# Layer 0 scan: one input product in four made by GpSimd from an SBUF copy of B's row

### What is the reference?

```python
h = _layernorm(x, axis=-1) * (1 + ca) + sa
x = x + ga * _L0_attn_ref(h, ...)          # the mixer below

x = jnp.clip(silu(conv(x)), 0, 1)
x_dbl = jnp.einsum('bld,ed->ble', x, W_x)
dt, Bm, Cm = split(x_dbl)                  # 8, 16, 16
dt = jnp.clip(jax.nn.softplus(...), 0.0001, 20.0)
A = jnp.exp(A_log)

def step(h, inp):
    u_t, dt_t, B_t, C_t = inp
    dA = jnp.exp(-dt_t[..., None] * A)
    h = dA * h + (dt_t * u_t)[..., None] * B_t[:, None, :]
    y = jnp.einsum('bdn,bn->bd', h, C_t)
    return (h, y)
h0 = jnp.zeros((b, D_INNER, D_STATE), dtype=x.dtype)
_, ys = jax.lax.scan(step, h0, xs)
```

### What does the change do?

GpSimd makes the input product of the last step of each group (e=1, hf=1), 32 in all, into a two-slot SBUF buffer `gin`, from `dtu` and a copy of B's row in SBUF; VectorE scans that step from `gin` instead of from PSUM. The row of B for that step goes through bank 3 and is copied to `brows` by ScalarE, as a third row beside the two of C. The other three steps of a group keep their banks and their products on VectorE, and TensorE may now write a bank of B's row when the step four earlier has been scanned. `brows` and `gin` lie in a part of `xp` that is free by then. One semaphore (`negA_exp`) is folded into another.

```diff
+        free = xp[:].rearrange("p e b n -> p (e b n)")
+        cs = free[:, 0:2 * S].rearrange("p (z n) -> p z n", z=2)
+        brows = free[:, 2 * S:2 * S + 2 * CH].rearrange("p (z n) -> p z n", z=2)
+        gin = free[:, 2 * S + 2 * CH:2 * S + 4 * CH].rearrange("p (z n) -> p z n", z=2)
...
+        ROW3 = 3
+        def by_gpsimd(q):
+            return q % per_n == per_n - 1
+
+        def nth(q):
+            return (per_n - 1) * (q // per_n) + q % per_n
...
         def tensor_scan():
...
-            def c_row(k, hf):
+            def c_row(k, i):
                 b, n = divmod(k, DS)
+                row, hf = (DS + n, i) if i < CPB else (n, CPB - 1)
...
-                pe.matmul(ps[:, 3, :], sel[:, DS + n, :], bc3[:, b * S + hf * CH:b * S + (hf + 1) * CH],
+                pe.matmul(ps[:, 3, :], sel[:, row, :], bc3[:, b * S + hf * CH:b * S + (hf + 1) * CH],
                           start=True, stop=True).then_inc(crow_mm, 1)
-                return crow, 2 * k + hf + 1
+                return crow, ROW3 * k + i + 1
 
             def b_row(q):
...
-                if q >= NB_:
-                    pe.wait_ge(scanned, q - NB_ + 1)
-                pe.matmul(ps[:, q % NB_, :], sel[:, n, :], bc3[:, b * S + hf * CH:b * S + (hf + 1) * CH],
+                if q >= per_n:
+                    pe.wait_ge(scanned, q - per_n + 1)
+                pe.matmul(ps[:, nth(q) % NB_, :], sel[:, n, :], bc3[:, b * S + hf * CH:b * S + (hf + 1) * CH],
                           start=True, stop=True).then_inc(brow, 1)
...
-                if q + 2 < NQ:
+                if q + 2 < NQ and not by_gpsimd(q + 2):
                     b_row(q + 2)
                 k, r = divmod(q, per_n)
-                if r < CPB and k + 1 < B * DS:
+                if r < ROW3 and k + 1 < B * DS:
                     bank3 = c_row(k + 1, r)
...
         def vector_scan():
             def multiply(q):
...
-                dv.tensor_tensor(ps[:, q % NB_, :], dtu[:, e, t0:t0 + CH], ps[:, q % NB_, :],
-                                 ALU.mult).then_inc(inputs, 1)
+                dv.tensor_tensor(bank, dtu[:, e, t0:t0 + CH], bank, ALU.mult).then_inc(inputs, 1)
...
-                if q + 1 < NQ:
+                if q + 1 < NQ and not by_gpsimd(q + 1):
                     multiply(q + 1)
                 if q < NQ:
                     b, n, e, hf = steps[q]
-                    dv.wait_ge(inputs, q + 1)
+                    k = q // per_n
+                    if by_gpsimd(q):
+                        dv.wait_ge(gp_inputs, k + 1)
+                        src = gin[:, k % 2, :]
+                    else:
+                        dv.wait_ge(inputs, nth(q) + 1)
+                        src = ps[:, nth(q) % NB_, :]
...
-                    dv.tensor_tensor_scan(hs[:, q % SL, :], dA[:, q % SL, :], ps[:, q % NB_, :],
+                    dv.tensor_tensor_scan(hs[:, q % SL, :], dA[:, q % SL, :], src,
                                           hs[:, (q - 1) % SL, CH - 1:CH] if hf else 0.0,
                                           ALU.mult, ALU.add).then_inc(scanned, 1)
...
         def scalar():
...
-            def c_row(k, hf):
-                ac.wait_ge(crow_mm, 2 * k + hf + 1)
-                if k >= 2:
-                    ac.wait_ge(times_c, (k - 1) * per_n)
-                ac.activation(cs[:, k % 2, hf * CH:(hf + 1) * CH], ps[:, 3, :], ACT.Copy).then_inc(crow, 1)
+            def c_row(k, i):
+                ac.wait_ge(crow_mm, ROW3 * k + i + 1)
+                if i < CPB:
+                    if k >= 2:
+                        ac.wait_ge(times_c, (k - 1) * per_n)
+                    dst = cs[:, k % 2, i * CH:(i + 1) * CH]
+                else:
+                    if k >= 2:
+                        ac.wait_ge(gp_inputs, k - 1)
+                    dst = brows[:, k % 2, :]
+                ac.activation(dst, ps[:, 3, :], ACT.Copy).then_inc(crow, 1)
...
         def gpsimd():
...
+            def multiply(k):
+                b, n, e, hf = steps[k * per_n + per_n - 1]
+                t0 = b * S + hf * CH
+                gp.wait_ge(crow, ROW3 * (k + 1))
+                gp.wait_ge(rows_step, ROWS * (b + 1))
+                if k >= 2:
+                    gp.wait_ge(scanned, (k - 1) * per_n)
+                gp.tensor_tensor(gin[:, k % 2, :], dtu[:, e, t0:t0 + CH], brows[:, k % 2, :],
+                                 ALU.mult).then_inc(gp_inputs, 1)
+
+            multiply(0)
             for q, (b, n, e, hf) in enumerate(steps):
...
                 gp.tensor_tensor(gs[:, q % SL, :], hs[:, q % SL, :], cs[:, k % 2, hf * CH:(hf + 1) * CH],
                                  ALU.mult).then_inc(times_c, 1)
+                if by_gpsimd(q) and k + 1 < B * DS:
+                    multiply(k + 1)
```

More of the change, by code:

```diff
@@ L359, in layer0_mixer @@
         gs = sb("gs", [P, SL, CH], ctx=ctx)
-        cs = xp[:].rearrange("p e b n -> p (e b n)")[:, 0:2 * S].rearrange("p (z n) -> p z n", z=2)
+        free = xp[:].rearrange("p e b n -> p (e b n)")
+        cs = free[:, 0:2 * S].rearrange("p (z n) -> p z n", z=2)
+        brows = free[:, 2 * S:2 * S + 2 * CH].rearrange("p (z n) -> p z n", z=2)
+        gin = free[:, 2 * S + 2 * CH:2 * S + 4 * CH].rearrange("p (z n) -> p z n", z=2)
         xz_mm, xz_x, xz_z = sem("xz_mm"), sem("xz_x"), sem("xz_z")
-        negA_exp, gz_min, l0_const = sem("negA_exp"), sem("gz_min"), sem("l0_const")
+        gz_min, l0_const, gp_inputs = sem("gz_min"), sem("l0_const"), sem("gp_inputs")
         conv, silu, u_ready = sem("conv"), sem("silu"), sem("u_ready")
@@ L444, in b_row @@
                 pe.wait_ge(rows_step, ROWS * b + BC3)
-                if q >= NB_:
-                    pe.wait_ge(scanned, q - NB_ + 1)
-                pe.matmul(ps[:, q % NB_, :], sel[:, n, :], bc3[:, b * S + hf * CH:b * S + (hf + 1) * CH],
+                if q >= per_n:
+                    pe.wait_ge(scanned, q - per_n + 1)
+                pe.matmul(ps[:, nth(q) % NB_, :], sel[:, n, :], bc3[:, b * S + hf * CH:b * S + (hf + 1) * CH],
                           start=True, stop=True).then_inc(brow, 1)
             y_start(0)
-            bank3 = c_row(0, 0)
-            bank3 = c_row(0, 1)
+            for i in range(ROW3):
+                bank3 = c_row(0, i)
             b_row(0)
@@ L547, in multiply @@
                 t0 = b * S + hf * CH
-                dv.wait_ge(brow, q + 1)
+                bank = ps[:, nth(q) % NB_, :]
+                dv.wait_ge(brow, nth(q) + 1)
                 dv.wait_ge(rows_step, ROWS * (b + 1))
-                dv.tensor_tensor(ps[:, q % NB_, :], dtu[:, e, t0:t0 + CH], ps[:, q % NB_, :],
-                                 ALU.mult).then_inc(inputs, 1)
+                dv.tensor_tensor(bank, dtu[:, e, t0:t0 + CH], bank, ALU.mult).then_inc(inputs, 1)
             vector_rows(0)
@@ L602, in scalar @@
             ac.wait_ge(*ld["l0"])
-            ac.activation(negA[:], alog[:], ACT.Exp).then_inc(negA_exp, 1)
+            ac.activation(negA[:], alog[:], ACT.Exp).then_inc(*a_step.up())
             for k in range(ET * NCH, 2 * ET * NCH):
@@ L629, in decay @@
                               scale=negA[:, e, n:n + 1]).then_inc(decayed, 1)
-            def c_row(k, hf):
-                ac.wait_ge(crow_mm, 2 * k + hf + 1)
-                if k >= 2:
-                    ac.wait_ge(times_c, (k - 1) * per_n)
-                ac.activation(cs[:, k % 2, hf * CH:(hf + 1) * CH], ps[:, 3, :], ACT.Copy).then_inc(crow, 1)
-            c_row(0, 0)
-            c_row(0, 1)
+            def c_row(k, i):
[9 more added lines that the diff above has]
+                ac.activation(dst, ps[:, 3, :], ACT.Copy).then_inc(crow, 1)
+            for i in range(ROW3):
+                c_row(0, i)
             ac.wait_ge(l0_const, NEGA)
@@ L655, in gpsimd @@
             gp.tensor_copy(sel[:], w["c_l0_sel"][:].unsqueeze(2).to_broadcast([96, 2 * DS, P])).then_inc(l0_const, 1)
-            gp.wait_ge(negA_exp, 1)
+            gp.wait_ge(*a_step.now())
             gp.tensor_scalar(negA[:], negA[:], -1.0, None, ALU.mult).then_inc(l0_const, 1)
@@ L666, in gpsimd @@
                 gp.wait_ge(scanned, q + 1)
-                gp.wait_ge(crow, 2 * k + hf + 1)
+                gp.wait_ge(crow, ROW3 * k + hf + 1)
                 if q >= SL:
```

### Where does the old version spend its time?

How to read it: one execution, slowest core, us unless ns; L and a number is a source line. 1 busy time by engine, 2 the same in 40 slices (tenths; PEclk the granted TensorE clock), 3 DMA queues, 4 the chain that set the end, 5 groups by cost and what they waited for, 6 DMA issues and landing times.

```text
span 1427.0 us, 17656 instructions
## 1 busy us (share of the span) xinstructions
PE 951.9 (67%) x5085; PEld 562.6 (39%) x5085; DVE 991.7 (69%) x1765; ACT 528.0 (37%) x1051; POOL 602.5 (42%) x565
## 2 busy tenths in 40 slices
PE   5456777777356685679999998758883630247672
PEld 4112222322223454333334443548883310247672
DVE  7899999999868827667777773364334999962223
ACT  2145454455011234404666667434442100122222
POOL 4334675677510032510111111135554769435563
PEclk9668899999756788857999999769997655658887
DMA  7000000000000020231211210231112000011113
GB/s 259 0 0 1 0 1 1 0 1 1 0 0 1 1 118 1 66 89 35 36 35 37 43 26 2 88 137 38 38 37 65 0 0 0 0 40 38 38 37 100
DMA packets 29437, 50.29 MB, mean 35 GB/s; under 512 B 8354, under 2 KB 16048, under 8 KB 28322
## 3 DMA queue, kind: packets, MB, share of 16 engines
q1 hardware_dynamic: 23202, 37.79, 9.4%
q0 software_dynamic: 4992, 9.28, 2.5%
q10 hardware_dynamic: 1152, 2.10, 0.4%
HBM read 38.50 MB, written 13.50 MB: 36 GB/s over the span
## 4 chain that ended last, share of the span: by engine, by line
PE 35%; DVE 30%; issue 17%; another core or an unknown queue 5%; ACT 5%; POOL 4%; DMA 3%; DVEq 1%; SPq 0%; ACTq 0%; POOLq 0%
PE ps L1492 5%; PE ps L1477 5%; PE ps L1429 4%; PE ps L2330 4%; DVE ps L550 3%; PE ps L2339 3%; DVE sb_hs L568 2%; DVE sb_u L506 2%; DVE sb_xn L165 2%; DVE sb_l_mxp L1606 2%; DVE sb_stats L142 1%; PE ps L851 1%; PE ps L1433 1%; PE ps L868 1%
## 5 line engine op out<-in xcount | busy, mean ns | idle before, releaser
L1606 DVE TENSOR_REDUCE sb_l_mxp<-ps 128x2 f32<-128x1024 f32 (+3 forms) x152 | 173.8, 1166 | 58.8 <-PE ps L1429 56.4
L670 POOL TENSOR_TENSOR sb_gs<-sb_hs,sb_xp 128x512 f32<-128x512 f32 x128 | 163.1, 1276 | 112.6 <-DVE sb_hs L568 112.6
L1549 ACT ACTIVATE sb_l_pT<-ps 128x512 f32<-128x512 f32 (+3 forms) x256 | 113.3, 506 | 92.2 <-PE ps L1477 89.6
L465 PE MATMUL ps<-sb_gs,sb_ident 128*128 128x512 f32 x256 | 134.7, 608 | 0.9 <-POOL sb_gs L670 0.9
L2330 PE MATMUL ps<-sb_f_xT,sb_f_shared 128*128 128x128 f32 x936 | 126.0, 288 | 0.0
L2339 PE MATMUL ps<-sb_sw_f_out,sb_f_hid 128*128 x624 | 92.6, 295 | 48.1 <-DVE sb_f_yb L2381 31.8
L2330 PEld LDWEIGHTS ps<-sb_f_xT,sb_f_shared 128*128 128x128 f32 x936 | 119.8, 205 | 0.0
L2395 POOL DMA_INDIRECT moe_y<-sb_f_yb,sb_f_rowi x78 | 78.8, 1011 | 88.0 <-DVE sb_f_yb L2381 73.0
L2339 PEld LDWEIGHTS ps<-sb_sw_f_out,sb_f_hid 128*128 128x128 f32 x624 | 82.5, 205 | 54.5 <-issue 54.5
L628 ACT ACTIVATE sb_dA<-sb_dt,sb_negA 128x512 f32<-128x512 f32 x128 | 88.0, 714 | 25.1 <-DVE sb_hs L568 25.1
L2390 POOL DMA_INDIRECT sb_f_inq<-moe_h,sb_f_toki x78 | 76.8, 985 | 39.5 <-issue 23.2
(11 more groups left out here) (369 smaller groups left out, 2055.8 us busy)
## 6 DMA issues: line engine op xcount, KB each, us to landing
sb_sw_f_in<-w_f_in SPq DMA_DIRECT2D x2, 2048.0 KB, 10.1
sb_sw_f_out<-w_f_out SPq DMA_DIRECT2D x2, 2048.0 KB, 12.9
sb_l_qk<-spill SPq DMA_DIRECT2D x18, 192.0 KB
sb_l_qk<-spill SPq DMA_DIRECT2D x54, 64.0 KB
spill<-sb_l_parts SPq DMA_DIRECT2D x12, 256.0 KB, 4.0
moe_y<-c_f_zero SPq DMA_DIRECT2D x1, 2048.0 KB, 9.4
sb_sw_f_up<-w_f_up SPq DMA_DIRECT2D x1, 2048.0 KB, 12.1
moe_h<-sb_f_rows SPq DMA_DIRECT2D x8, 256.0 KB, 4.4
```

Of the source, the lines that this page charges most:

```text
L465: pe.matmul(ps[:, 4 + e * CPB + hf, :], ident[:], gs[:, p % SL, :], start=False, stop=n == DS - 1).then_inc(acc, 1)
L670: gp.tensor_tensor(gs[:, q % SL, :], hs[:, q % SL, :], cs[:, k % 2, hf * CH:(hf + 1) * CH], ALU.mult).then_inc(times_c, 1)
L1549: ac.activation(pT[e % 3][:, h, 0:width], ps[:, 4 + n_bank % 3, 0:width], ACT.Exp, scale=L2_SCALE).then_inc(exped, 1)
L1606: dv.tensor_reduce(dst, src, AX_X, ALU.max).then_inc(max_out, 1)
```

### How fast was the old version?

| | |
|---|---|
| median of 3 runs | 1431.06 us (1429.67 to 1431.89) |
| profiled execution | 1428.34 us, span 1427.0 us |
| VectorE busy over the span | 991.7 us (69%) |
| GpSimd busy over the span | 602.5 us (42%) |
| VectorE in the stretch 172 to 196 us, in the scan | 24.00 of 24.00 us |
| GpSimd in that stretch | 17.45 us |
| TensorE in that stretch, granted clock | 18.82 us, 1.00 |
| ScalarE in that stretch | 11.81 us |

### What did the forecast say?

GpSimd was to become the bound: 6.1 us of products plus 1.13 for the scan, with losses say 7.33 us a group against 6.96. The 0.37 us times 32 groups made 12 us, so 1443 us, range 1431 to 1453.

### What happened to the run time?

Slower: a run takes 1.2% more time than it did.

The kernel after takes 1449.59 us (median of 10 runs, 1440.11 to 1460.05) against 1431.48 us for the kernel before (10 runs, 1429.02 to 1438.46). The ratio is 1.0117 with a 95% interval of 1.0084 to 1.015: slower, by 12 to 21 us. The profiled execution of after has a span of 1447.9 us, 20.9 more than that of before. From the first scan to the end of the last the stage lasts 260.9 us (116.68 to 377.62) where it lasted 245.5 (115.87 to 361.34).

A forecast was written before the change was run, and what follows sets the result against it.

The forecast's parts named there:

- What bounds the stage: Scan stage: VectorE never rests and takes 6.96 us per group of four steps; GpSimd has 5.1 us and otherwise waits.
- What is taken away: VectorE in the scan: one product in four removed, 0.59 us a group, leaving 6.37 us for VectorE alone.
- What GpSimd gains in work: GpSimd in the scan: a fifth product a group, five at 1.22 us distance, 6.1 us, which alone would still fit.
- The exclusion: Fourth scan, reading dA and gin from SBUF, and GpSimd's SBUF reads exclude each other, costing GpSimd about 1.13 us a group.
- the open step: Carrying the exclusion, seen for products behind the scan stage, over to scans, for which no profile row showed it.
- The size: Scan group: GpSimd becomes the bound at an estimated 7.33 us instead of 6.96, 0.37 us more in each of 32 groups.
- 1.13 for the scan: GpSimd's loss per group to the fourth scan: its 1.27 us less 0.14 us of overlap hidden.
- 0.1 for losses: Estimated allowance per group for phases in which VectorE waits for GpSimd, taking 7.23 us to 7.33.
- the case without the exclusion: Scan takes no part in the exclusion; VectorE bounds the group at 6.37 to 6.5 us, kernel 1415 us; chance of faster 0.16.

### Why was the prediction right?

The main cause of the slowdown is the place of one operand. A scan of VectorE that reads both tensors from SBUF does not run beside a GpSimd product that reads SBUF: the one that starts second is held until the other ends. In the kernel after, the fourth scan of every group (decay and GpSimd's product `gin`, both in SBUF) took 2.08 us on average instead of 1.27, and the group 7.35 us instead of 6.96. With that one operand read from PSUM and all else left, the fourth scan took 1.26 us, the group 6.36, and the kernel 1417.0 us beside 1426.2 for the kernel before on that chip. (There it scanned the product of another step: the work is the same, the result is not, so this is a measurement and no kernel to use.)

- **What bounds the stage.** The prediction read from back-to-back VectorE rows that VectorE bounds the scan at 6.96 us a group, and that GpSimd, at 5.1 us, waits for it. Right.
- **What is taken away.** It took 0.59 us for the dropped product, the distance from its start to the start of its scan, and not its 0.67 us of busy time: 6.37 us a group for VectorE alone. The kernel with the fourth scan from PSUM ran at 6.36.
- **What GpSimd gains in work.** Five products at 1.22 us of distance were to take 6.1 us and to fit alone. They took 6.18 from the start of the first to the end of the last. With the fifth product made and not used, the group stayed at 6.96 us; the kernel was 0.2 to 0.8% slower.
- **The exclusion.** It was read from rows behind the scan stage, a VectorE product and the GpSimd products beside it, which lengthened each other, and carried over to scans. That was the open step, and it held: with GpSimd's work unchanged and only VectorE's fourth product written to SBUF and scanned from there, the scan took 1.92 us and the kernel 1.45% more (0.94 to 1.96%), with 7.62 us a group. The Trainium skill, SBUF — State Buffer, section "Who interferes with whom", names a VectorE instruction with two SBUF inputs and a GpSimd instruction that reads SBUF as such a pair; these runs agree, for a scan too.
- **The size.** The sum put a group at 7.33 us (6.1 for GpSimd, 1.13 for the scan, 0.1 for losses), and it took 7.35 (6.18, 1.09 and 0.08). The forecast had the scan holding GpSimd up in the middle of its products. In the ordinary group it is the other way: the scan starts second, waits about a microsecond for the GpSimd product under way, and then GpSimd idles 1.16 us, because its next product needs this very scan. Both orders cost about the same: in the last group of the stage the scan started first, and the GpSimd product took 2.18 us instead of 1.27, 1.06 of them after the scan's end. So the exclusion was forecast rightly and its order was not. That the group came out within 0.02 us is partly luck: the 0.1 for losses was a round allowance.
- **What the sum left out.** It charged 0.37 us to 32 groups, 12 us in all, for a time of 1443. That is the lower end of what was measured: the median was 1449.6, and the ratio's interval stands for 12 to 21 us. The ordinary groups gave 10.3 us. GpSimd's four small instructions in the middle of the second sequence were not in the sum: the two groups around them grew by 3.3 us, and with the four moved behind the scan they took 14.7 us instead of 17.2 in the one execution traced, so 2.5 us are theirs. They make GpSimd late, TensorE waits for it, and TensorE's next row of B reaches VectorE after 3.4 us of idle time. Two intervals in which VectorE does other work grew by 1.3 and 1.0 us (the first by 0.95 with the fifth product made and not used, the second by 0.02), and the first scan came 0.8 us later (it varies between 115.0 and 117.2 us over the six traces); no run tried what in them it was.
- **What stays open.** Of the 20.9 us between the two profiled spans, 16.3 lie ahead of the end of the last scan. The rest lies in 1064 to 1073 us behind the scan, which the change does not touch and which took different times in each of the six traces; the kernel before alone spread over 9 us.

The way to a gain was there. The forecast gave 1415 us, 16 below the kernel before, for the case without the exclusion; with the scan's input in PSUM the kernel was 0.7% faster (0.4 to 1.0), about 10 us, and its last scan ended 13.4 us earlier. The change as made doesn't get it because GpSimd's product lies in SBUF; no run tried another place for it, or another order of GpSimd's work.

### What carries over to other kernels?

When work moves from VectorE to GpSimd through an SBUF buffer, look at what VectorE then reads: a consumer with both tensor inputs in SBUF and a GpSimd instruction that reads SBUF add up instead of overlapping (here 6.18 us of products and 1.09 of scan). Cost such a pair as a sum on both engines, and compare that sum, with every other instruction of GpSimd in it, to the old bound. The profile shows the loss as a longer busy instruction with no idle time before it, so compare the mean of the same operation by its operands' memories, not the idle columns.

### What did the runs show of the hardware?

The held scan ends 1.08 to 1.09 us after GpSimd's product, although it takes 1.27 us alone, so 0.18 to 0.19 us of it are hidden behind the wait. A start value that is read from SBUF does not count as the second tensor: scans with decay from SBUF, start value from SBUF and input from PSUM took 1266 ns on average beside GpSimd's products.

Small GpSimd instructions take part in the exclusion too. A 128x4 instruction started 0.17 us after a scan from SBUF (293.39 and 293.22) took 1.13 us and ended 0.03 us after it. With the scan's input in PSUM the same instruction, 0.16 us after the start of such a scan, took 0.23 us:

```profile
273.29 1.27 DVE L588 TENSOR_TENSOR_SCAN sb_hs<-sb_dA,sb_hs,ps 128x512 f32<-128x512 f32 x1
273.45 0.23 POOL L157 TENSOR_SCALAR sb_rstd<-sb_meanvar 128x4 f32<-128x4 f32 x1
```

Whether a small instruction also holds a scan can't be told: the one of 1.04 us from 292.36 ended 0.18 us after the scan of 293.22 had started, no more than a held scan hides, and the scan took its 1.27 us.

The chain of waits misleads here. For the kernel after, between 172 and 192 us, it gives only 12.7% to GpSimd's products and passes through ScalarE's copies and TensorE's rows, since it follows the scan's start, at 182.52 us. The start did not matter: GpSimd's product ran until 183.68 and the scan could not proceed before. With GpSimd's work, ScalarE's copies and TensorE's rows all left in place and only the exclusion gone, the group fell to 6.36 us.
